# Second-norm statistics of rows by ScalarE squares and accumulated sums, with a reordered drain and other early fillers

## The edit

For the second norm, the residual instruction on VectorE also accumulates each row's sum (`accum_out`), GpSimd multiplies the sum by -1/128, and ScalarE squares the rows about that mean with an accumulated sum of squares, from which VectorE makes the variance. Blocks 0 to 6 go this way; the last block (7) takes its variance from `bn_stats` and `bn_aggr` as before, and its mean from the sum. In the drain GpSimd computes the weights of block 6 ahead of the shared add of block 4 and of the scatters of block 7, and issues all eight scatters of block 7 ahead of the shared add of block 5. ScalarE makes the first silu of block 7 ahead of its tanh, and copies the shared rows of block 6 after the last silu. TensorE computes the third up product of block 6 ahead of the transpose of block 7. One more filler matmul stands in each of periods 1 and 2, and in period 2 the two fillers are split.

```diff
@@ -204,6 +204,9 @@
...
         minus = sb("minus", [P, NT])
+        sum2 = sb("sum2", [P, NT])
+        square2 = sb("square2", [P, NT])
+        spare2 = sb("spare2", [P, NT, P])
         nmr2 = sb("nmr2", [P, NT])
@@ -310,6 +313,7 @@
...
         s_nmean2 = sem("s_nmean2")
+        s_square2 = sem("s_square2")
         s_xn2 = sem("s_xn2")
@@ -819,14 +823,18 @@
...
                 on(up, i - 3, 3)
+                if i < 3:
+                    keep_busy(ff[1], 1)
                 on(means, i - 1, i + 1, i - 2)
...
                     project(i + 1, 3)
-                    keep_busy(ff[1], 2)
+                    keep_busy(ff[1], 1)
                 on(transpose_x2, i - 2, i)
+                if i == 2:
+                    keep_busy(ff[1], 1)
                 if i != 2:
@@ -878,8 +886,8 @@
...
                 up(b, 1)
+                up(b, 2)
                 transpose_x2(c, 0)
-                up(b, 2)
                 logits(c)
@@ -1064,6 +1072,14 @@
...
                 ins.then_inc(s_xn2, 1)
+
+            def square_x2(b):
+                wait(act, s_nmean2, b + 1)
+                wait(act, s_var2, b)
+                for t in range(NT):
+                    ins = act.activation(spare2[:, t, :], xall[:, b * NT + t, :], ACT.Square, bias=nmean2[:, t:t + 1],
+                                         accum_out=square2[:, t:t + 1])
+                ins.then_inc(s_square2, 1)
 
@@ -1173,6 +1189,7 @@
...
                 on(finish_decay, i + 1)
+                on(square_x2, i - 1)
                 on(silu_chunk, i - 2, 1)
@@ -1187,6 +1204,7 @@
...
                 take_shared(z)
+                square_x2(b)
                 silu_chunk(a, 0)
@@ -1209,13 +1227,13 @@
...
                 silu_chunk(b, 3)
+                silu_chunk(c, 0)
                 weigh(c)
-                silu_chunk(c, 0)
                 take_shared(a)
                 silu_chunk(c, 1)
-                take_shared(b)
                 silu_chunk(c, 2)
                 silu_chunk(c, 3)
+                take_shared(b)
                 take_shared(c)
@@ -1332,9 +1350,10 @@
...
 
-                wait(pool, s_st, 2 * b + 2)
+                wait(pool, s_x2, b + 1)
                 wait(pool, s_st2, b)
-                pool.tensor_tensor(nmean2[:, :], mv2[:, :, 0], minus[:, :], ALU.mult).then_inc(s_nmean2, 1)
+                wait(pool, s_square2, b)
+                pool.tensor_tensor(nmean2[:, :], sum2[:, :], minus[:, :], ALU.mult).then_inc(s_nmean2, 1)
 
@@ -1343,7 +1362,7 @@
...
 
-            pool.memset(minus[:, :], -1.0)
+            pool.memset(minus[:, :], -1.0 / P)
             pool.memset(gather_v[:, :, :], 0.0).then_inc(s_gather, 1)
@@ -1378,7 +1397,6 @@
...
                 on(scatter, i - 3, 0, 2)
-                on(negate_mean, i - 2)
                 on(query, i, 1)
@@ -1400,6 +1418,7 @@
...
                 on(score_gap, i - 2)
+                on(negate_mean, i - 1)
                 if i == 2:
@@ -1413,19 +1432,19 @@
...
                 scatter(z, 0, 2)
-                negate_mean(a)
                 query(c, 1)
...
                 query(c, 3)
-                scatter(z, 4, 7)
+                scatter(z, 4, 6)
+                negate_mean(b)
+                scatter(z, 6, 7)
                 query(c, 4)
...
                 query(c, 5)
-                negate_mean(b)
                 query(c, 6)
@@ -1442,14 +1461,14 @@
...
                 offset_2(c, NB + 4)
-                scatter(b, 2, 8)
+                scatter(b, 2, 7)
+                weights(b)
                 add_shared(z)
+                scatter(b, 7, 8)
                 score_gap(c)
                 number_rows(c)
-                scatter(c, 0, 6)
-                weights(b)
+                scatter(c, 0, 8)
                 add_shared(a)
-                scatter(c, 6, 8)
                 weights(c)
@@ -1651,18 +1670,19 @@
...
                 wait(dve, s_out, b + 1)
+                wait(dve, s_nmean2, b)
                 bank = at[0] if b == NB - 1 else bbank
...
                     xt = xall[:, b * NT + t, :]
-                    ins = dve.scalar_tensor_tensor(xt, o, orstd[:, t:t + 1], xt, ALU.mult, ALU.add)
+                    ins = dve.scalar_tensor_tensor(xt, o, orstd[:, t:t + 1], xt, ALU.mult, ALU.add,
+                                                   accum_out=sum2[:, t:t + 1])
                 ins.then_inc(s_x2, 1)
...
                 dve.wait_ge(s_x2, b + 1)
-                wait(dve, s_st2, b)
                 dve.memset(carrier[:, 0:1], 0.0)
-                link = Chain(dve, s_st, 2 * b)
+                link = Chain(dve, s_st, 0)
                 for t in range(NT):
@@ -1673,8 +1693,13 @@
...
 
-                wait(dve, s_st, 2 * b + 2)
-                dve.tensor_scalar(squares(b)[0][:, NT * H + NT:NSQ], mv2[:, :, 1], 1e-5, None, ALU.add).then_inc(s_var2, 1)
+                if b < NB - 1:
+                    wait(dve, s_square2, b + 1)
+                    ins = dve.tensor_scalar(squares(b)[0][:, NT * H + NT:NSQ], square2[:, :], 1.0 / P, 1e-5, ALU.mult, ALU.add)
+                else:
+                    wait(dve, s_st, 2)
+                    ins = dve.tensor_scalar(squares(b)[0][:, NT * H + NT:NSQ], mv2[:, :, 1], 1e-5, None, ALU.add)
+                ins.then_inc(s_var2, 1)
 
@@ -1777,7 +1802,6 @@
...
                 on(update, i, 6)
-                on(statistics_2, i - 1)
                 on(product, i - 2, 0)
```

## The computation

```python
x = x + ga * attn(layernorm(x) * (1 + ca) + sa)      # gated linear attention, 16 heads of 8, S[t] = f S[t-1] + k v
h = layernorm(x) * (1 + cb) + sb                     # second norm: mean and variance over 128 columns
x = x + gb * ffn(h)

def _layernorm(x, axis=-1, eps=1e-05):
    m = jnp.mean(x, axis=axis, keepdims=True)
    v = jnp.var(x, axis=axis, keepdims=True)
    return (x - m) / jnp.sqrt(v + eps)

# ffn: 2 shared experts on every row, and the 2 of 8 routed experts with the highest logits,
# weighted by a softmax of the two logits; an expert is silu(h @ w1.T) * (h @ w3.T) @ w2.T
```

## Where the time went without the edit

| | before |
|---|---|
| time, median of 3 runs | 420.96 us (418.74 to 424.94) |
| profiled execution: time, span | 418.44 us, 416.3 us |
| busy TensorE, VectorE, ScalarE, GpSimd | 374.6, 314.5, 186.6, 262.0 us |
| mean granted TensorE clock | 0.984 |
| first chunk of work and periods (0 to about 212 us) | attention scans of all blocks |
| drain (about 212 to 277 us) | last norms, shared experts, scatters |
| routed tiles (about 277 to 390 us) | 71 tiles of 128 rows |
| final sums and stores (about 390 to 416 us) | |

### One profiled run, no edit

One profiled execution on the slowest core, in us unless ns is written; L12 is line 12 of the kernel. 1 busy time (PEld: TensorE's weight loads), 2 busy tenths in 40 slices (PEclk: granted clock), 3 DMA queues, 4 the chain that ended last, 5 costly groups with the idle time before them and its releaser, 6 DMA issues. The chain is left out here.

```text
span 416.3 us, 8115 instructions
## 1 busy us (share of the span) xinstructions
PE 374.6 (90%) x2060; PEld 250.5 (60%) x2060; DVE 314.5 (76%) x905; ACT 186.6 (45%) x480; POOL 262.0 (63%) x354
## 2 busy tenths in 40 slices
PE   8989997889989999899799977779998998999886
PEld 4434542544736638456274635658887887888454
DVE  5788899989999999999999754326665665666637
ACT  3453345436553555335243440225554554555360
POOL 1243454748858948679488777515886886688621
PEclk9999989989999999999999999699999999999999
DMA  8475736542433434444330113121332233232196
GB/s 241 113 164 136 251 111 174 154 100 69 122 89 97 110 82 110 100 109 103 82 84 26 47 40 93 32 59 47 92 95 76 81 101 90 67 91 69 45 393 208
DMA packets 35886, 45.33 MB, mean 109 GB/s; under 512 B 5370, under 2 KB 22658, under 8 KB 35698
## 3 DMA queue, kind: packets, MB, share of 16 engines
q1 hardware_dynamic: 31522, 35.92, 32.4%
q0 software_dynamic: 4320, 8.89, 6.5%
HBM read 17.03 MB, written 12.03 MB: 70 GB/s over the span
## 5 line engine op out<-in xcount | busy, mean ns | idle before, releaser
L1280 POOL TENSOR_TENSOR qS<-S,qT 128x512 f32<-128x512 f32 x56 | 71.3, 1274 | 50.5 <-DVE S L1602 27.6
L1471 POOL DMA_INDIRECT y_dram<-S x71 | 70.7, 996 | 18.1 <-issue 16.3
L1302 POOL DMA_INDIRECT h_dram<-h,target_i x56 | 56.4, 1007 | 15.2 <-issue 15.2
L1845 DVE COPY qS<-ff 128x256 f32<-128x256 f32 x71 | 30.2, 425 | 41.3 <-PE ff L932 41.3
L607 PE MATMUL ff<-hT,watt 128*128 128x512 f32 x76 | 42.5, 645 | 3.1 <-ACT decay L1013 2.2
L1589 DVE TENSOR_TENSOR at<-vs,obank 128x512 f32<-128x512 f32 x64 | 43.6, 683 | 0.3
L1237 ACT ACTIVATE S<-ff 128x256 f32<-128x256 f32 x71 | 27.3, 384 | 35.1 <-PE ff L925 34.7
L1602 DVE TENSOR_TENSOR_SCAN S<-decay,S,at 128x512 f32<-128x512 f32 x32 | 40.8, 1274 | 0.6
L1602 DVE TENSOR_TENSOR_SCAN S<-decay,at 128x512 f32<-128x512 f32 x32 | 38.8, 1214 | 0.7
L923 PE MATMUL ff<-w_hi,vs 128*128 x71 | 34.1, 481 | 4.7 <-issue 3.2
L1095 ACT ACTIVATE work<-ff 128x512 f32<-128x512 f32 x32 | 19.0, 594 | 41.1 <-PE ff L752 41.1
(11 more groups left out here) (254 smaller groups left out, 817.9 us busy)
## 6 DMA issues: line engine op xcount, KB each, us to landing
vs<-vT SPq DMA_DIRECT2D x64, 256.0 KB, 3.0
S<-h_dram SPq DMA_DIRECT2D x71, 64.5 KB, 1.8
xall<-in_x SPq DMA_DIRECT2D x8, 256.0 KB, 5.6
work<-in_w13T SPq DMA_DIRECT2D x8, 256.0 KB, 3.1
w_hi<-y_dram SPq DMA_DIRECT2D x4, 512.0 KB, 4.9
w_lo<-y_dram SPq DMA_DIRECT2D x4, 512.0 KB, 8.1
out<-xall SPq DMA_DIRECT2D x7, 256.0 KB, 2.7
w_sb<-in_w2T SPq DMA_DIRECT2D x1, 1280.0 KB, 6.9
```

Source lines behind the costliest of these rows:

```text
L1280: pool.tensor_tensor(qS[:, v, :], S[:, v, :], qT[:, b % 2, :], ALU.mult).then_inc(s_qS, 1)
L1302: pool.indirect_dma_start(out=h_dram[:, :], out_offset=bass.IndirectOffsetOnAxis(ap=target_i[:, b % 2, k, t:t + 1], axis=0), in_=token_row ...
L1471: pool.indirect_dma_start(out=y_dram[:, :], out_offset=bass.IndirectOffsetOnAxis(ap=rows[:, u, P:P + 1].bitcast(I32), axis=0), in_=y_sb[:, ...
L1845: dve.tensor_copy(t_GT[:, u % RING, :], ff[2 + u % 2][:, 0:HID]).then_inc(s_tGT, 1)
```

## Measured

Run time went down by 3.1%.

| | before | after |
|---|---|---|
| time, median of 4 runs | 420.75 us (418.74 to 424.94) | 405.42 us (403.3 to 407.39) |
| ratio of the runs, 95% interval | | 0.9685 (0.964 to 0.973) |
| profiled execution: time, span | 418.44 us, 416.3 us | 403.3 us, 401.4 us |
| mean granted TensorE clock | 0.984 | 0.996 |

The kernel became 3.15% faster by the ratio, 13.3 us of 420.75; the medians differ by 15.3 us. The ratio counts undisturbed runs alone and belongs to a kernel before of about 418.6 us (405.42 / 0.9685), which is where its many later runs lie (medians 418.75 and 418.86 us).

What follows compares the result with a forecast made beforehand. The prediction took VectorE and TensorE together to hold the kernel from the second to the last block. From 420.96 us it took 4.5 for the statistics and 6.5 for the drain, giving 410 us, range 404 to 417.

Steps and rivals of the forecast that it cites:

- The drain, 6.5 us: After the last periods: 7 us lie on the path to the first routed tile, counted as 6.5 us saved.
- the pause: In the drain, TensorE's down product for block 6 waits 5.00 us for the shared rows; this wait goes.
- the clock's part: In the drain, that down product takes 5.86 us at granted clock 0.83; without the pause about 2 us returns.
- GpSimd's scatters: In the drain, they end only about 2.5 us earlier and could take over as the limit.
- The statistics, 4.5 of 7.3 us: Second norm, seven of eight blocks: 7.3 us off VectorE after the sums' cost, 4.5 us counted because TensorE has little free.
- the 0.2 us a block of the estimate: Residual on VectorE: the accumulated sum gives back 0.2 us a block, 1.4 us in all, with no row pricing it.
- The fillers, "worth nothing either way": Early periods on TensorE: the two added fillers change the time by nothing in the sum.
- The third up product, 0: In the drain on TensorE: moved ahead, it fills a short wait, worth 0.
- The strongest way to the other side: VectorE waits 2 us for the relay in seven periods, drain gives nothing: about 430 us; chance of slower 0.04.

## Afterwards

### Why the prediction was right in its total and wrong about the fillers

The main causes of the 3.15% are two. The first is a wait in the drain: GpSimd computed the weights of block 6 behind six scatters of block 7, ScalarE stood 10.38 us for them, and TensorE's down product stood 5.00 us behind ScalarE. With the reordered drain alone the kernel took 412.09 us where before took 418.75, ratio 0.9857 (0.9814 to 0.99), so 6.0 us; with the weights moved alone, 412.9 us. The second is TensorE's clock in the early periods: two added filler matmuls hold it up (from 40 to 95 us it is 1.00 in the profile with them and 0.84 in the one without; over the whole span it is 0.981 to 0.996 in four runs with them and 0.965 to 0.969 in five without). With them taken out of the changed kernel it took 412.59 us, ratio 0.9843 (0.9818 to 0.9868) where the changed kernel has 0.9685 (0.964 to 0.973), so 6.6 us. The statistics, the title of the change, brought 1.2 us by themselves (0.9972, 0.9937 to 1.0006), which is not clear of zero, and nothing beside the reordered drain as long as the fillers were out (ratio 0.9843 with the statistics, 0.9857 without). In the profiles they shorten the three steady periods by 1.6 us in every kernel that has them, and the early ones only beside the fillers.

- **The total** was given as 410 us, 404 to 417, and 405.42 us were measured: inside, 1.4 us above the lower end and 4.6 us below the likeliest case. Part of this is luck, as two misses cancel: the 4.5 us of the statistics did not come without the fillers, and the fillers, put at nothing, brought 6.6 us beside the rest.
- **The drain, 6.5 us**: right in mechanism and size. Alone it measured 6.0 us. Of its predicted parts, the pause went (5.00 us), and the clock's part (the down product took 5.86 us and then 3.57) came back too. GpSimd's scatters did not take over: the chain of the changed kernel runs through TensorE's products there.
- **The statistics, 4.5 of 7.3 us**: the mechanism held where the clock was full. VectorE lost 1.10 us a steady period (1.24 - 0.2 = 1.04 was estimated), the period 0.55, and TensorE limits the rest: with half of some up products left out, three steady periods fell from 78.10 to 75.66 us. The accumulated sums cost less than the 0.2 us a block of the estimate: the residuals of three steady periods were busy 3.38 us and then 3.52. The sum tacitly took the same saving for the early periods. There nothing arrived with the statistics alone (79.62 us for 79.39), and 2.0 us arrived with the fillers there as well (75.88 us for 77.87).
- **The fillers, "worth nothing either way"**: this is the step that failed. The prediction looked at the clock in the drain only and gave the early stretches none. From 40 to 95 us the granted clock was 0.94 before, 0.91 with the statistics alone, 0.84 with statistics and drain, and 1.00 with the fillers alone and in the changed kernel. The runs show that the parts do not add: the fillers are worth 6.6 us beside the other two parts (0.9843 without them, 0.9685 with them), and 0.8 us alone (0.9982, 0.9943 to 1.0022). The likely reason is that VectorE, once quicker, waits for what TensorE makes at half clock: in the changed kernel without the fillers it stood 4.00 us for the router's logits and 1.83 us for a silu in the early periods, where before had one wait of 0.8 us for a silu. No run has the drain and the fillers without the statistics, so it is argued and not isolated that the statistics are the part that needs them; the drain changes nothing in the early periods.
- **The third up product, 0**: the whole rest of the drain's reordering is worth about 1 us in the profiles, which no run isolates further.
- **The strongest way to the other side** was that VectorE would stand in the relay over GpSimd and ScalarE, 2 us a block. In the changed kernel it stood 0.9 us in all. With the statistics alone it did stand 2.26 us, in one early period, while TensorE's clock was low.

The Trainium skill, page "Perfetto Trace Analysis", section "Identifying the Most-Contended Engine", says that matmul busy time is a poor measure of how near TensorE is to its limit, and names the work done against the peak and the share of weight loads in its place. This case agrees on the busy time: TensorE was busiest, 50.20 of 55 us, in the kernel that got the least done in that stretch. The weight loads did not tell the low clock apart either, with 25.58 us there and 24.35 in the changed kernel.

What stays open: what brings the clock down is not shown, nor whether a quicker VectorE lowers it. The 0.91 with the statistics alone and the 0.84 with statistics and drain come from the same early instructions, and each kernel has one profile only. From 205 to 245 us six of the eight profiles have low spells too, all but those of before and of the changed kernel; what they cost is not worked out.

### What to carry to other kernels

Where two engines limit together, freeing one is worth what the other lets through, and if the other is TensorE, its granted clock has to be priced first: the same two fillers were worth 0.8 us alone and 6.6 us beside the other two parts. In an in-order queue, look for tiny instructions (here two of 0.18 us that make the weights) that stand behind long ones and that another engine waits for: moving them ahead gave 4.4 us (0.9894) of a gain of 6.0 (0.9857), by ratios whose intervals overlap. Test parts alone and also take each out of the whole, because here the alone gains came to 1.9% and the whole to 3.15%.

### What the runs showed of the hardware that was not expected

- **The granted clock fell without a pause.** In the changed kernel without the added fillers it was 1.00 from 75.2 to 75.4 us and 0.50 from 75.6 us on, behind 16 records of products 16 and 1 columns wide and at the start of 8 more, and the longest idle time of TensorE in the 12 us before was 0.87 us. The Trainium skill, page "TensorE: Matmul & The Clock Gate", section "Why this matters for your kernels", asks that no long idle gap stand between bursts of matmuls; here the clock fell with none. That the narrow products bring it down is not shown. At their place in that period it fell in one of five profiles without a filler of 512 columns between them and in none of three with one; in the period before it fell in four of five without and in one of three with.
- **Start-up has two lengths by chance.** With the same instructions the first normalised k started at 18.19 and 18.45 us in two profiles and between 20.96 and 21.44 in six. In the longer start-up 12 of the first matmuls took 2.70 us for 1.47, nearly twice as long, as at half clock, while the granted clock is recorded as 1.00 in both, so the record of the clock does not show it. The Trainium skill, page "TensorE: Matmul & The Clock Gate", section "Part 1: The HAM clock gate", says that the ramp at a kernel's start varies from run to run; the 3 us here agree. Such chances may be part of the 4 us over which runs of one kernel spread (403.3 to 407.39).
- **An accumulated sum is nearly free on VectorE.** It is a second instruction of 83 ns, but the four residuals of a block, with their sums, start 0.27 to 0.28 us apart and were busy only 0.05 us a period longer (3.38 and 3.52 us in three), and VectorE's work fell by 1.10 of the 1.24 us of the statistics. On ScalarE the four squares and their sums cost 1.51 us a period, on an engine with room.
